# Extra tokens' weights loaded first, and their keys, values, g and output products made in the prologue

**Profile.** How to read it: one execution, slowest core, us unless ns; L and a number is a source line. 1 busy time by engine, 2 the same in 40 slices (tenths; PEclk the granted TensorE clock), 3 DMA queues, 4 the chain that set the end, 5 groups by cost and what they waited for, 6 DMA issues and landing times.

```text
span 266.3 us, 5765 instructions
## 1 busy us (share of the span) xinstructions
PE 227.3 (85%) x1802; PEld 197.3 (74%) x1802; DVE 197.4 (74%) x548; ACT 117.2 (44%) x422; POOL 54.6 (20%) x138
## 2 busy tenths in 40 slices
PE   0289769999479998999899979998999899989784
PEld 0279656889268996799588968896779777976683
DVE  2774967788544987789686988697859895977573
ACT  3235625153306354627342754363456345524451
POOL 3430070114100341033202330134003600300000
PEclk9999977999959997999799999997999999988999
DMA  7992121019902500151005100510041002000101
GB/s 230 259 261 105 51 71 37 2 55 202 192 3 66 173 19 2 45 157 57 0 25 172 55 0 25 172 55 0 25 172 55 0 25 74 0 0 2 49 0 52
DMA packets 12181, 19.61 MB, mean 74 GB/s; under 512 B 1462, under 2 KB 8470, under 8 KB 12166
## 3 DMA queue, kind: packets, MB, share of 16 engines
q1 hardware_dynamic: 11343, 18.30, 24.5%
q10 hardware_dynamic: 823, 1.11, 1.4%
HBM read 14.17 MB, written 2.62 MB: 63 GB/s over the span
## 4 chain that ended last, share of the span: by engine, by line
DVE 36%; PE 34%; issue 9%; ACT 8%; DMA 4%; SPq 4%; POOL 2%; DVEq 1%; ACTq 0%; POOLq 0%
DVE neg_max L819 7%; ACT probs L627 7%; DVE k_blocks L799 4%; PE bank_d L1071 4%; SPq L404 4%; PE scores L1226 3%; DVE ca_less L706 3%; PE bank_a L1076 3%; PE turned L1214 3%; DVE scores L882 3%; PE bank_d L1122 2%; PE bank_d L1322 2%; PE bank_d L1076 2%; DMA wca_t<-in_Wq_ca 2%; PE scores L1071 2%
## 5 line engine op out<-in xcount | busy, mean ns | idle before, releaser
L627 ACT ACTIVATE probs<-scores,neg_max 128x124 f32<-128x124 f32 x128 | 44.6, 377 | 12.8 <-DVE neg_max L819 12.8
L819 DVE TENSOR_REDUCE neg_max<-scores 128x4 f32<-128x512 f32 (+1 forms) x64 | 40.7, 674 | 6.2 <-PE scores L1198 3.4
L1076 PE MATMUL bank_a<-xT_r,wq_r 128*120 128x256 f32 (+1 forms) x192 | 29.2, 305 | 11.6 <-DVE xT_r L734 11.6
L616 ACT ACTIVATE probsT<-turned 128x512 f32<-128x512 f32 x32 | 17.4, 594 | 46.2 <-PE turned L1214 46.2
L1076 PEld LDWEIGHTS bank_a<-xT_r,wq_r 128*120 128x120 f32 (+1 forms) x192 | 25.8, 196 | 13.1 <-issue 12.9
L1269 PE MATMUL bank_d<-v_sb,probsT 124*128 124x40 f32 x256 | 31.3, 278 | 0.0
L1269 PEld LDWEIGHTS bank_d<-v_sb,probsT 124*128 124x128 f32 x256 | 30.7, 192 | 0.0
L627 ACT ACTIVATION_READ_ACCUMULATOR probs<-scores,neg_max 128x1 f32 x128 | 28.2, 220 | 0.0
L1226 PE MATMUL scores<-k_blocks,qT 120*128 120x372 f32 (+2 forms) x96 | 24.9, 398 | 0.0
L1322 PE MATMUL bank_d<-wout_r,hsT_r 128*128 128x320 f32 x128 | 24.1, 330 | 0.0
L451 POOL TENSOR_TENSOR m_parts<-m,zeros 128x64 bf16<-128x64 f32 x7 | 2.3, 323 | 104.8 <-ACT m L523 104.8
(11 more groups left out here) (134 smaller groups left out, 426.7 us busy)
## 6 DMA issues: line engine op xcount, KB each, us to landing
xT<-in_x_cols SPq DMA_DIRECT2D x8, 384.0 KB, 3.8
x_h<-in_x_heads SPq DMA_DIRECT2D x8, 360.0 KB, 3.4
x_sb<-in_x SPq DMA_DIRECT2D x8, 320.0 KB, 3.2
vw_stack<-vw_part SPq DMA_DIRECT2D x16, 160.0 KB, 4.8
out<-out_sb SPq DMA_DIRECT2D x16, 160.0 KB, 1.8
ctxT<-in_ctx_cols SPq DMA_DIRECT2D x8, 256.0 KB, 3.8
wqT<-in_WqT ACTq DMA_DIRECT2D x1, 506.2 KB, 7.5
wq<-in_Wq ACTq DMA_DIRECT2D x1, 480.0 KB, 4.6
```

Of the source, the lines that this page charges most:

```text
L616: nc.scalar.activation(probsT[:, 4 * half:4 * half + 4, :], turned[half].rearrange("k (h q) -> k h q", h=4), ACT.Exp) \
L627: last = nc.scalar.activation(probs[:, h, 0:keys], scores[half][:, k * keys:(k + 1) * keys], ACT.Exp, bias=neg_max[:, h:h + 1], accum_out= ...
L819: v.tensor_reduce(neg_max[:, 4 * half:4 * half + 4], scores[half][:, 0:4 * keys].rearrange("q (h k) -> q h k", h=4), AX.X, ALU.max, negate ...
L1076: ins = mm(dst, stationary(w, half, c), moving(w, half, c), start=first and i == 0, stop=last and i == len(steps) - 1)
```

**Timings so far.**

| | before |
|---|---|
| median of 3 runs | 267.98 us (267.97 to 268.68) |
| the profiled execution | 268.11 us, span 266.3 us |
| TensorE (PE) busy | 227.3 us, 85% |
| weight loads (PEld) | 197.3 us, 74% |
| VectorE (DVE) | 197.4 us, 74% |
| ScalarE (ACT) | 117.2 us, 44% |
| GpSimd (POOL) | 54.6 us, 20% |
| chain that ended last | DVE 36%, PE 34%, issue 9%, ACT 8%, DMA 4%, SPq 4%, POOL 2% |

**Reference program.**

```python
B, S, H, CAD, T, HEADS = 16, 128, 320, 192, 4, 8
enc, ca = ctx[:, :S - T], ctx[:, S - T:]              # 124 keys, 4 extra tokens for each sequence
hs = mha(x @ Wq, enc @ Wk, enc @ Wv)                  # softmax(q k^T / sqrt(40)) v for each head
ca_q1 = einsum('btc,th->bch', ca, Wq_ca)[:, indices]  # 128 of the 192 channels
ca_hs1 = mha(ca_q1, x, x)
ca_hs2 = mha(ca_hs1 @ Wq, ca @ Wk_ca, ca @ Wv_ca)     # over the 4 extra tokens
out = (hs + ca_hs2) @ Wout + b_out + x
```

**Change tried.** Loads: the extra tokens' columns, Wk_ca, Wv_ca and Wout_heads go first on SyncE's queue, and the mask, the picked channels, WqT and Wq on ScalarE's. The host sends Wq with the 32 columns of the extra tokens already multiplied into it, so the mask product on VectorE is gone. The prologue begins with k2T, v2T, G0 to G2 and VW0 to VW3, ahead of and between QM, MT and QT01; CA1 follows QT01. G1 moves from ring D (VectorE) to ring A (ScalarE), `g_out` uses two instructions where it used three, the stack of the extra channels (`stack_ca`) moves from VectorE to GpSimd, the split of wq (high part) from VectorE to ScalarE. The copies into vw_stack are issued ahead of the first pair. `late` is gone from the first pair.

```diff
@@ -115,30 +115,25 @@
 
 
 
-LATE_D = [["v2T"], ["VW0", "VW1"], ["VW2", "VW3"], ["CA1"]]
-
-
 def of_a(end, front):
 
     return end * ["P3T"] + front * ["QM", "MT", "XG", "QT01", "V0", "V1"]
 
 
-def of_d(late, end, front):
-
-    return (end * ["hsT0"] + ["PV0"] + late * LATE_D[0] + end * ["out0"]
-            + front * ["KT2"] + late * LATE_D[1] + end * ["out1"] + ["PV1"]
-            + front * ["KT01"] + late * LATE_D[2] + front * ["MsT"] + ["PV2"]
-            + late * LATE_D[3] + ["PV3"])
-
-
-RING_A = Ring(["QM", "MT", "k2T", "QT01", "G0", "V0", "G2", "V1", "XG"],
+def of_d(end, front):
+
+    return (end * ["hsT0"] + ["PV0"] + end * ["out0"] + front * ["KT2"] + end * ["out1"] + ["PV1"]
+            + front * ["KT01"] + front * ["MsT"] + ["PV2", "PV3"])
+
+
+RING_A = Ring(["k2T", "G0", "G1", "G2", "QM", "MT", "QT01", "V0", "V1", "XG"],
               of_a(0, 1), of_a(1, 1), of_a(1, 0), ["P3T"])
-RING_D = Ring(["CA0", "MsT", "G1", "KT2", "KT01"],
-              of_d(1, 0, 1), of_d(0, 1, 1), of_d(0, 1, 0), ["out0", "out1"])
-
-
-def attention(nc, x, x_cols, x_heads, ctx_cols, ca_cols, ca_picked, Wq, WqT, Wk, Wv, Wq_ca, Wk_ca,
-              Wv_ca, Wout, Wout_heads, masks_in, out):
+RING_D = Ring(["v2T", "VW0", "VW1", "CA0", "VW2", "VW3", "CA1", "MsT", "KT2", "KT01"],
+              of_d(0, 1), of_d(1, 1), of_d(1, 0), ["out0", "out1"])
+
+
+def attention(nc, x, x_cols, x_heads, ctx_cols, ca_cols, ca_picked, Wq, WqT, Wk, Wv, Wk_ca, Wv_ca,
+              Wout, Wout_heads, masks_in, out):
     with ExitStack() as stack:
         def sb(name, shape, dt=F32):
             return stack.enter_context(nc.sbuf_tensor(name, shape, dt))
...
@@ -295,12 +288,14 @@
         def g_out(masked, src, r):
 
 
-            for c in range(NC):
-                heads = 3 if c < 2 else 2
-                for j in range(3 if r < 2 else 2):
-                    last = masked(g_blocks[:, r, :, j, 3 * TD * c:3 * TD * c + heads * TD],
-                                  src[0:KC, c * B * 3 * TD:c * B * 3 * TD + B * heads * TD]
-                                      .rearrange("p (b n) -> p b n", b=B), hmask[:, 0, j, 0:1])
+            wide = 3 * TD
+            for j in range(3 if r < 2 else 2):
+                masked(g_blocks[:, r, :, j, 0:2 * wide].rearrange("p b (c n) -> p c b n", c=2),
+                       src[0:KC, 0:2 * B * wide].rearrange("p (c b n) -> p c b n", c=2, b=B),
+                       hmask[:, 0, j, 0:1])
+                last = masked(g_blocks[:, r, :, j, 2 * wide:HD],
+                              src[0:KC, 2 * B * wide:2 * B * wide + B * 2 * TD]
+                                  .rearrange("p (b n) -> p b n", b=B), hmask[:, 0, j, 0:1])
             return last
 
         block = stack.enter_context(nc.Block())
...
@@ -343,25 +338,32 @@
                 sp.dma_start(out[bass.ds(row, 1)].rearrange("b s h -> (b s) h"), out_sb[:, b, :]) \
                     .then_inc(out_free[b], 16)
 
+            sp.dma_start(caT[:], ca_cols).then_inc(loaded_caT, 16)
+            sp.dma_start(wk_ca[:], Wk_ca).then_inc(loaded_wca, 16)
+            sp.dma_start(wv_ca[:], Wv_ca).then_inc(loaded_wv_ca, 16)
+            sp.dma_start(wout_heads[:], Wout_heads).then_inc(loaded_wh, 16)
             load_xT(0)
-            sp.dma_start(caQ[:, :], ca_picked).then_inc(loaded_ca, 16)
             load_ctx(0)
-            sp.dma_start(caT[:], ca_cols).then_inc(loaded_caT, 16)
             sp.dma_start(wk[:, :, 0:HID], Wk).then_inc(loaded_wk, 16)
             sp.dma_start(wv[:], Wv).then_inc(loaded_wv, 16)
             load_xh(0)
-            for w2, w2_sb in ((Wk_ca, wk_ca), (Wv_ca, wv_ca)):
-                sp.dma_start(w2_sb[:], w2).then_inc(loaded_wca, 16)
-            sp.dma_start(wout[:], Wout).then_inc(loaded_wout, 16)
-            sp.dma_start(wout_heads[:], Wout_heads).then_inc(loaded_wh, 16)
-            load_x(0, 0)
-            load_x(2, 1)
             sp.wait_ge(x_split, X_SPLIT)
             load_xT(1)
             sp.wait_ge(ctx_split, CTX_SPLIT)
             load_ctx(1)
+            sp.dma_start(wout[:], Wout).then_inc(loaded_wout, 16)
             sp.wait_ge(a_filled, RING_A.no("prologue", "XG")[0] + 1)
             load_xh(1)
+            load_x(0, 0)
+            load_x(2, 1)
+
+            sp.wait_ge(d_drained, RING_D.no("prologue", "VW3")[0] + 1)
+            for slot, part in enumerate(VW_PART):
+                for r in range(4):
+                    sp.dma_start(
+                        vw_stack[HT * slot:HT * slot + HT].bitcast(F32)
+                            .rearrange("p (n s) h -> p n s h", s=4)[:, :, r, :],
+                        vw_parts[part][HT * r:HT * r + HT].bitcast(F32)).then_inc(vw_stacked, 16)
 
             def fixed(value):
 
@@ -398,13 +400,6 @@
 
             body(At(0, 0, 0, "first"))
 
-            sp.wait_ge(d_drained, RING_D.no(At(0, 0, 0, "first"), "VW3")[0] + 1)
-            for slot, part in enumerate(VW_PART):
-                for r in range(4):
-                    sp.dma_start(
-                        vw_stack[HT * slot:HT * slot + HT].bitcast(F32)
-                            .rearrange("p (n s) h -> p n s h", s=4)[:, :, r, :],
-                        vw_parts[part][HT * r:HT * r + HT].bitcast(F32)).then_inc(vw_stacked, 16)
             with sp.Fori(0, (PAIRS - 2) // 2 - 1) as j:
                 body(At(j, 2, 1, "mid"))
                 body(At(j, 2, 2, "mid"))
...
@@ -445,6 +440,33 @@
             for b in range(2):
                 gp.memset(out_sb[:, b, 0:2], 0.0).then_inc(out_free[b], 16)
 
+            def stack_ca():
+
+                pool.wait_ge(loaded_ca, 16)
+                pool.wait_ge(ca_split, 1)
+                gp.tensor_tensor(ca_parts[:, 0, :], caQ[:, :], zeros[:, 0:B * T], ALU.add) \
+                    .then_inc(ca_split, 1)
+                pool.wait_ge(ca_split, 2)
+                gp.tensor_tensor(ca_rest[:, :], caQ[:, :], ca_parts[:, 0, :], ALU.subtract) \
+                    .then_inc(ca_split, 1)
+                pool.wait_ge(ca_split, 3)
+                gp.tensor_tensor(ca_parts[:, 1, :], ca_rest[:, :], zeros[:, 0:B * T], ALU.add) \
+                    .then_inc(ca_split, 1)
+                pool.wait_ge(ca_split, 4)
+                wide = [t.rearrange("q (b t) -> q b t", t=T).unsqueeze(2)
+                        .broadcast_to([S, B, 4, T])
+                        for t in (ca_parts[:, 0, :], ca_parts[:, 1, :], ca_rest[:, :])]
+                for slot, part in enumerate(CA_PART):
+
+                    dst = ca_stack[:, :, :, T * slot:T * slot + T]
+                    if part == 2:
+                        gp.tensor_tensor(dst, wide[2], wide[1], ALU.subtract).then_inc(ca_split, 1)
+                    else:
+                        gp.tensor_copy(dst, wide[part]).then_inc(ca_split, 1)
+
+            pool.wait_ge(zeroed, 2)
+            stack_ca()
+
             def split(src, rest, parts, base, done):
 
 
...
@@ -527,28 +549,19 @@
                 act.wait_ge(a_filled, n + 1)
                 return bank_a[bank]
 
-            act.dma_start(wq[:, :, 0:HID], Wq).then_inc(loaded_wq, 16)
-            act.dma_start(masks[:].rearrange("p l c h t -> p (l c h t)"), masks_in) \
-                .then_inc(loaded_own, 16)
-            act.dma_start(wca_t[:], Wq_ca).then_inc(loaded_own, 16)
+            act.dma_start(hmask[:].rearrange("p c h t -> p (c h t)"), masks_in).then_inc(loaded_own, 16)
+            act.dma_start(caQ[:, :], ca_picked).then_inc(loaded_ca, 16)
             act.dma_start(wqT[:], WqT).then_inc(loaded_wqT, 16)
-
-            act.wait_ge(loaded_xT, 16)
-            copy(xT_r[0][:], xT[:]).then_inc(x_split, 1)
-            act.wait_ge(loaded_ctx, 16)
-            copy(ctxT_r[0][:], ctxT[:]).then_inc(ctx_split, 1)
+            act.dma_start(wq[:], Wq).then_inc(loaded_wq, 16)
 
             def high_weight(w, parts, full):
                 copy(parts[:, 0:full + 1], w[:]).then_inc(w_high, 1)
 
-            act.wait_ge(zeroed, 1)
-            act.wait_ge(loaded_wk, 16)
-            high_weight(wk, wk_r, CP - 1)
             def setup(name):
 
                 src = piece("prologue", name)
                 if name == "k2T":
-                    act.wait_ge(loaded_own, 32)
+                    act.wait_ge(loaded_own, 16)
                     for j in range(3):
                         ins = nc.scalar.activation(
                             k2_blocks[:, :, :, TD * j:TD * j + TD],
...
@@ -629,15 +642,25 @@
                             bias=neg_max[:, h:h + 1], accum_out=sums[:, par, h:h + 1])
                     last.then_inc(exped, 1)
 
+            setup("k2T")
+            setup("G0")
+            setup("G1")
+            act.wait_ge(loaded_wq, 16)
+            copy(wq_r[:, 0:XC], wq[:]).then_inc(wq_split, 1)
+            setup("G2")
+            act.wait_ge(loaded_xT, 16)
+            copy(xT_r[0][:], xT[:]).then_inc(x_split, 1)
+            act.wait_ge(loaded_ctx, 16)
+            copy(ctxT_r[0][:], ctxT[:]).then_inc(ctx_split, 1)
```

(172 more changed lines are left out.)

**Estimate beforehand.** Two limits were taken: TensorE's wait for vw_stack in the second pair, and TensorE's own chain, with the products on it, in the first. Terms -4.8 - 6.5 + 3.5 = -7.8 us gave 260 us, range 255 to 265.

**Outcome.** New time over old: 0.9687, so faster.

The changed kernel takes 259.98 us (median of 10 runs, 258.24 to 261.94); the kernel before, in the same rounds, 268.59 us. The ratio is 0.9687, with a 95% interval of 0.9641 to 0.9732: 3.1%, or 8.4 us. All ratios here are of runs in the faster of a kernel's two states, so they can differ a little from the quotient of the medians. The profiled execution took 259.03 us, with a span of 257.2 us.

The account below looks back on a forecast made before the run.

Parts of the forecast that it names:

- The 4.8 us should go whole.: Second pair: TensorE's 4.8 us wait for vw_stack vanishes, as its copies go out some 20 us earlier.
- can only be issued after the last product: End of the first pair: vw_stack's sixteen copies wait for the last product of extra values with the output weight.
- The 6.56 us of products leave the first pair.: First pair: two product groups on TensorE's chain, 3.24 and 3.32 us, go; nothing counted for v2T and CA1.
- The prologue is 3.5 us longer.: Prologue: QM starts 6 us later, 2.5 us is given back, so the first pair starts 3.5 us later.
- The step that ScalarE's new work delays the split of xT and QM: Prologue: 8.3 us of ScalarE work goes first; xT split at about 16 us, QM near 17.5, 6 us later.
- the products now run while TensorE otherwise waits for loads, and cost nothing there: Prologue: the moved products fill TensorE's waits for loads and add no time.
- The sum: Whole kernel: -4.8 for the wait, -6.5 for the products, +3.5 for the later first pair, -7.8 us in all.
- The other side: Prologue loads delay each other, QM near 24 us; first pair saves only 1 us: 271.7 us; chance of slower 0.06.

**Why the prediction was right in its time and wrong in two of its terms.**

The forecast was 260 us with a range of 255 to 265; 259.98 us was measured. The main cause of the gain is the wait for vw_stack together with a slow stretch of TensorE behind it, 7.3 us in the profiles of before and after. With the work left in the prologue and only the copies issued as late as before, the kernel took 266.8 us: 6.5 of the 8.4 us gained were gone, with a wait 1 us longer than in the kernel before. With the work left in the first pair, the products grouped there and the copies brought forward, it took 262.6 us: 5.6 us gained without the move. The grouping with the copies still late gave 0.9888 of the kernel before (0.9809 to 0.9967), so how much of the 5.6 us the copies bring is not settled by the times; in the profile the way from the second pair's start to its QM fell from 16.80 to 10.63 us. That the work moved into the prologue brought the smaller part, 1.9 us against the kernel before in the run with the late copies. That the sum came out at 260 us is in part luck, because its terms erred in opposite directions.

- **"The 4.8 us should go whole."** They did, but the term was too small. Before, TensorE stood from 70.23 to 74.99 us, the granted clock fell to 0.50 (1.2 GHz) at 74.12 us and stayed there until 80.94 us; the way from the first use of vw_stack to the next QM took 9.22 us. In the changed kernel, with no wait, it took 6.52 us at a clock of 1.00. The stretch is worth 7.3 us in the profiles, not 4.8. In all eight profiles of this case the same way took 8.74 to 9.22 us behind a wait (three profiles) and 6.51 to 6.68 us without one (five). A kernel that filled the wait with useless matmuls, its copies in their old place, ran at 1.00 behind it, took 6.51 us for the same way and 265.53 us in all, 0.992 of the kernel before. The Trainium skill, "TensorE: Matmul & The Clock Gate", section "HAM oscillation — how this bites in real kernels", describes matmuls that run at half rate after a wait for a DMA; this case's trace agrees, with 0.50 from 74.12 us on.
- **The copies "can only be issued after the last product".** True of the kernel before, where the last drain of the products ended at 58.70 us and the copies followed at 58.71 us. But there was a second hold behind that one. With all four products made earlier in the first pair the copies still left at 59.49 us, because SyncE's program has the load of x_h ahead of them, and that load waits for XG. Only when they were put ahead of that load did they leave at 53.03 us. The changed kernel removes both holds: its copies leave at 38.1 us. The Trainium skill, "DMA: Bandwidth & Descriptors", section "Rules for kernel authors", advises to issue a DMA early and to wait for it late; here the copies' start at 38.1 us for a use at 70.18 us shows what that does, no wait at all.
- **"The 6.56 us of products leave the first pair."** Right in size, a little high: the first pair went from 36.49 to 30.65 us, 5.84 us shorter. More than the products left it: v2T and CA1 went too, and TensorE's busy time there fell by 8.8 us (31.94 to 23.12). 3.0 us of that came back as longer waits: for GpSimd's ctxT_r 2.4 us where it was 0.8, for ScalarE's by_tile 1.9 us where it was 0.5. That the pair also waits for other engines, as the prediction said of v2T and CA1, holds.
- **The prologue is 3.5 us longer.** It is 5.65 us longer in the two profiles: 36.57 us for 30.92 us. The size is not sure to a microsecond: a second profile of the changed prologue gave 35.62 us, and four more of the prologue before 30.07 to 32.27 us. The step that ScalarE's new work delays the split of xT and QM was right in kind: the split starts at 17.46 us where 16 was forecast, QM at 19.95 us where 17.5 was. What was missed there is v2T, 2.43 us on the chain between k2T and G0, and VectorE's queue ahead of QM. The step that failed is "the products now run while TensorE otherwise waits for loads, and cost nothing there". VW0 and VW1 run ahead of QM, where TensorE still waits 2.1 us for xT_r; VW2 and VW3 stand behind QM, in no such wait. VW2 is on the chain between QM and MT, for 3.01 us in a stretch at half clock (0.50 from 20.65 to 24.06 us) and for 1.63 us at 1.00 in the second profile, and VectorE's drains stand between its other steps. Without VW2 and VW3 the first pair started at 34.15 us, 1.5 to 2.4 us earlier than in the two profiles with them; the time of that kernel, 258.81 us from four scattered runs, cannot be told from 259.98.
- **The sum.** Predicted: -4.8 for the wait, -6.5 for the products, +3.5 for the prologue. In the two profiles: -7.3, -5.8 and +5.65, and -1.6 us after the second pair's QM. That last part has no counterpart in the change: the same 1373 matmuls run there at a mean clock of 0.96 before and 0.98 after, with four stretches of 3.4 to 3.5 us at half clock before and two after. It is no more than the scatter: in the eight profiles that part, the same work in each, lasts 180.0 to 182.7 us.
- **The other side.** The slower case had QM at 24 us and the products' time swallowed by other engines. QM came at 19.95 us, not at 24, and the first pair gave nearly all of the products' time.

Left open: the two halves taken alone, 5.6 us for the grouped products and early copies and 1.9 us for the moved work, add up to 7.5 of the 8.4 us; the intervals are about 2 us and 1 us wide to either side, so whether anything is left over is not settled. Nor is it shown where the 1.9 us of the moved work lie: prologue and first pair together differ by only 0.2 us in the profiles of before and after, less than the profiles of one prologue differ among themselves. The rest of the change (the host's multiplied Wq, G1 on ScalarE, the channel stack on GpSimd, the order of the loads) was not taken out by itself in any run.

**What to carry to other kernels.**

Price a wait of TensorE by the wait and by the matmuls behind it: compare their duration with the same matmuls of a later round before you write the term. When a transfer comes late, read what stands ahead of it in its own queue as well as what makes its data; an early issue may be had for a reordered line. Work that is moved into a stretch because an engine idles there costs nothing only if it lies off the chain of that stretch, and an engine that starts late there may be waiting on a chain which the moved work lengthens.

**What was not expected of the hardware.**

Useless matmuls in place of a wait made the kernel faster (0.992, interval 0.9879 to 0.9961): the granted clock behind them was 1.00, where it fell to 0.50 behind the wait. The clock also falls without a long wait: in the changed kernel it stood at 0.50 from 174.26 to 177.66 us. The longest wait of TensorE that had ended since 166 us was 0.5 us, for `ca_stack`, and one of 0.8 us, for `ca_less`, was under way (173.78 to 174.59 us). The window of that stretch (length, busy time of PE, PEld, DVE, ACT and POOL with instructions, granted clock, DMA share, GB/s):

```profile
174.26:177.66 3.40, 3.07 (x19) 2.20 (x23) 2.24 (x6) 1.59 (x4) 0.32 (x1) 0.50 0.00 0
```

And issuing adds up here: in the changed kernel the 16 copies of 160 KB took SyncE 10.5 us from the start of the first issue (38.1 us) to that of the last (48.6 us), with a median of 0.61 us for one.
